# LSTM sweeps on eight cores: the change of the state formed ahead of the next chunk's input share

## What was changed

In VectorE's program of the LSTM the block that waits for the state of step s-2 and forms its change now stands ahead of the block that waits for the gates of step s and forms the input share. Operations, sizes, types and semaphores are the same. Rough steps do not reach the moved branch, since it asks for `before >= rough`; steps 26 to 51 have both blocks.

```diff
@@ dve, lstm @@
                             dve.tensor_tensor(state, l_ifo[:, i, 2, :], l_tc[:, i, :], ALU.mult).then_inc(l_h_ready, 1)
-                    if s < n:
-
-                        if k < rough:
-                            dve.wait_ge(l_ifo_ready, s + 1)
-                        else:
-                            dve.wait_ge(l_i_ready, nth(s, k0, rough))
-                        dve.wait_ge(l_g_ready, s + 1)
-                        dve.tensor_tensor(ig, ifo[:, j, 0, :], cell, ALU.mult).then_inc(l_ig_ready, 1)
                     if s >= LAG and before >= rough:
 
                         change = l_d[before % 2][:, i * CH + 1:(i + 1) * CH + 1]
...
                             dve.tensor_tensor(change, state, l_guess(i), ALU.subtract).then_inc(l_d_ready, 1)
                         else:
                             dve.tensor_copy(change, state).then_inc(l_d_ready, 1)
+                    if s < n:
+
+                        if k < rough:
+                            dve.wait_ge(l_ifo_ready, s + 1)
+                        else:
+                            dve.wait_ge(l_i_ready, nth(s, k0, rough))
+                        dve.wait_ge(l_g_ready, s + 1)
+                        dve.tensor_tensor(ig, ifo[:, j, 0, :], cell, ALU.mult).then_inc(l_ig_ready, 1)
                     if s in beside:
                         beside[s]()
```

## The program it belongs to

```python
xz = jnp.einsum('ntd,dk->ntk', x, Wx) + b
def step(carry, xz_t):
    prev_h, prev_c = carry
    z = xz_t + prev_h @ Wh
    ai, af, ao, ag = jnp.split(z, 4, axis=1)
    i, f, o = jax.nn.sigmoid(ai), jax.nn.sigmoid(af), jax.nn.sigmoid(ao)
    g = jnp.tanh(ag)
    next_c = f * prev_c + i * g
    next_h = o * jnp.tanh(next_c)
    return ((next_h, next_c), next_h)
...
x = x + attention(lstm(x))
x = x + experts(gru(x))
```

## The kernel as it stood

| what | value |
|---|---|
| time, median of 3 runs | 121.11 us (121.1 to 121.35) |
| the profiled execution's own time | 122.21 us |
| its span, slowest core (6) | 120.5 us; other cores 119.1 to 119.5 us |
| granted TensorE clock, all cores | 1.000 |
| busy share PE / DVE / ACT / POOL | 90% / 90% / 82% / 27% |
| exact scan of step 25 starts | 30.01 us |
| exact scan of step 51 starts | 52.89 us |

### Its profile

The page is one execution under the profiler, slowest core; times in us unless marked ns, Lnnn a source line. Parts: engine busy times, 40 slices in busy tenths (PEclk is TensorE's granted clock), DMA queues, the critical chain, the costliest instruction groups (busy, mean ns, idle before and its releaser), DMA issues.

```text
span 120.5 us, 3703 instructions; the slowest of 8 cores (119.1 to 120.5 us)
## 1 busy us (share of the span) xinstructions
PE 108.9 (90%) x1141; PEld 87.8 (73%) x1141; DVE 107.8 (90%) x426; ACT 98.4 (82%) x441; POOL 32.5 (27%) x91
## 2 busy tenths in 40 slices
PE   4899999999999899999998887889997999999992
PEld 1279989989656589979875444458775899988881
DVE  2796999999999999996789998999997999998883
ACT  4177999989999998997599999999986999773720
POOL 7610200000546454432500000003543454441000
PEclk9999999999999999999999999999999999999999
DMA  2527232332330000000000000000000000000001
GB/s 48 170 74 257 90 92 90 92 87 87 101 85 0 0 5 0 3 3 5 0 0 0 5 0 3 3 0 5 0 0 0 3 5 0 3 0 0 8 0 30
DMA packets 4103, 4.08 MB, mean 34 GB/s; under 512 B 232, under 2 KB 3696, under 8 KB 4080
## 3 DMA queue, kind: packets, MB, share of 16 engines
q1 hardware_dynamic: 3936, 3.74, 10.3%
q10 hardware_dynamic: 144, 0.08, 0.6%
HBM read 3.76 MB, written 0.07 MB: 32 GB/s over the span
## 4 chain that ended last, share of the span: by engine, by line
PE 38%; ACT 26%; DVE 21%; issue 7%; DMA 4%; POOL 1%; DVEq 1%; SPq 0%; ACTq 0%; POOLq 0%
PE ps L1131 37%; ACT l_tc L538 5%; DVE g_rough L966 4%; DMA wx_x<-in_wx_x 4%; ACT l_ifo L552 3%; ACT l_ifo L548 3%; DVE g_h L966 3%; DVE l_c L779 3%; ACT l_ifo L551 3%; DVE g_new L942 2%; ACT ps L544 2%; DVE ps L948 2%; ACT g_rz L603 2%; ACT g_rz L606 2%; ACT g_rz L607 2%
## 5 line engine op out<-in xcount | busy, mean ns | idle before, releaser
L488 POOL TENSOR_TENSOR l_h<-l_ifo,l_tc 128x128 f32<-128x128 f32 x26 | 12.0, 462 | 27.8 <-ACT l_tc L538 27.8
L538 ACT ACTIVATE l_tc<-l_c 128x128 f32<-128x128 f32 (+1 forms) x52 | 16.5, 316 | 0.6
L1131 PE MATMUL ps<-warm_rhs 128*128 128x256 bf16 (+2 forms) x71 | 14.6, 323 | 1.5 <-POOL warm_rhs L442 1.5
L508 POOL TENSOR_TENSOR g_rh<-g_r,g_h 128x128 f32<-128x128 f32 x24 | 11.0, 457 | 12.9 <-ACT g_r L603 12.9
L1131 PE MATMUL ps<-g_rough,gu_lead 128*128 128x128 f16 x64 | 11.1, 223 | 3.3 <-DVE g_rough L966 1.0
L966 DVE TENSOR_TENSOR_SCAN g_rough<-g_rz,g_rough,g_new 128x128 f16<-128x128 f16 x24 | 11.9, 497 | 0.6 <-ACT g_rz L607 0.3
L548 ACT ACTIVATE l_ifo<-ps 128x384 f16<-128x384 f32 x24 | 11.4, 476 | 0.0
L1131 PE MATMUL ps<-g_rh,rest 128*128 128x128 f32 x56 | 11.2, 282 | 0.0
L552 ACT ACTIVATE l_ifo<-ps 128x256 f32<-128x256 f32 x28 | 11.1, 395 | 0.0
L1131 PEld LDWEIGHTS ps<-g_rough,gu_lead 128*128 128x128 f16 x64 | 5.5, 97 | 7.5 <-DVE g_rough L966 7.1
L1131 PE MATMUL ps<-l_rough,wh_lead 128*128 128x128 f16 x96 | 10.8, 221 | 0.0
(11 more groups left out here) (207 smaller groups left out, 379.5 us busy)
## 6 DMA issues: line engine op xcount, KB each, us to landing
w<-in_W SPq DMA_DIRECT2D x8, 256.0 KB
rest<-in_rest SPq DMA_DIRECT2D x1, 768.0 KB, 4.7
wx_x<-in_wx_x SPq DMA_DIRECT2D x1, 320.0 KB, 4.0
wh<-in_Wh SPq DMA_DIRECT2D x1, 256.0 KB, 2.6
wx_x<-in_wx_x SPq DMA_DIRECT2D x1, 192.0 KB, 4.6
small<-in_small ACTq DMA_DIRECT2D x1, 80.0 KB, 3.7
out<-sums SPq DMA_DIRECT2D x1, 64.0 KB, 1.6
b<-in_b SPq DMA_DIRECT2D x1, 4.0 KB
```

What stands on the lines that cost most here:

```text
L488: pool.tensor_tensor(l_h[:, j * CH + 1:(j + 1) * CH + 1], l_ifo[:, j, 2, :], l_tc[:, j, :], ALU.mult).then_inc(l_exact_h_ready, 1)
L508: pool.tensor_tensor(g_rh[k % 2][:, j, :], g_r[:, j, :], states[:, j * CH:(j + 1) * CH], ALU.mult).then_inc(g_exact_rh_ready, 1)
L538: act.activation(tc[:, i, :], l_c[:, i * CH:(i + 1) * CH], ACT.Tanh).then_inc(l_tc_ready, 1)
L1131: return pe.matmul(out_, lhsT, rhs, start=start, stop=True, skip_group_check=True)
```

## Timing with the edit

New time over old: 1.0338, so slower.

The changed kernel takes 125.18 us (median, 125.14 to 126.31) against 121.13 us beside it: 1.0338 times as long, 95% interval 1.0309 to 1.0367, or 4.05 us slower. The forecast was 124.1 us in a range from 122.4 to 125.4.

The account below looks back on a forecast made before the run. The prediction took the two-step loop through GpSimd as the bound, growing from 1.65 to 1.99 us; 26 steps go from 22.88 to 25.7 us, with side terms +2.9 to +3.2 us, giving 124.1 us, range 122.4 to 125.4.

Parts of the forecast that it names:

- A loop of two steps through GpSimd: In the steady exact sweeps, scan, tanh, state, change, scan set the old pace: 1.65 us for two steps, 0.825 each.
- The change cannot start noticeably earlier, since the state isn't there earlier: Put first on VectorE, the change still waits for GpSimd's product, which it already follows by 0.07 us.
- The share comes behind the wait for GpSimd and lengthens the two-step loop: Behind the change, the input share comes 0.20 us later, and the scan, which reads it, starts 0.33 us after it.
- The loop becomes 1.99 us, a step 0.99: New two-step loop through GpSimd and the share: 0.51 + 0.42 + 0.53 + 0.20 + 0.33 = 1.99 us.
- VectorE's own order asks for only 0.93: VectorE's work in a step of the new order: change 0.20, share 0.33, scan about 0.40, together 0.93 us.
- The four steps with the second change add some tenths, and shrinking records take some tenths away: Steps 26 to 51: corrections to 25.7 us, with fewer engine collisions shortening records; sum +2.9 to +3.2 us.
- Nothing behind the LSTM gives it back: After the LSTM: no later part of the kernel recovers the +2.9 to +3.2 us.
- The way to the other side: If TensorE's loop bound, a change up to 0.21 us earlier per four steps saves 1.3 us: 119.8 us; faster: chance 0.04.

## Looking back

### Why the prediction was right, and which term was too small

The main cause: in the old order VectorE worked on the change of the state (l_d) while the result of the input share (i * g) was on its way to the scan that reads it. In the new order nothing stands between share and scan, and VectorE idles: the share holds the engine for 0.20 us, the scan starts 0.39 us behind its start. The forget gate, the scan's other input, had been ready for 0.54 us by then. An extra operation of 0.20 us put into that gap in all 26 steps left the time where it was to within 0.2 us (1.0335 against 1.0338 times the old kernel); the same operation added to the old order cost 3.0 us. The share's wait for the state adds to it: with that wait alone, and the order else as it was, the old kernel took 1.8 us more. Where GpSimd's product was cut to 32 of its 128 columns (which leaves part of the states out), so that no steady step waited for it, the changed kernel was still 2.8 us slower than the old one, with VectorE's own order (0.18 + 0.38 + 0.40 = 0.96 us a step against 0.825) as its limit. So either alone slows the kernel, by 1.8 and 2.8 us, and together they cost 4.05.

Point by point:

- A loop of two steps through GpSimd (scan, tanh, state, change, scan) sets the old pace: the length, 1.65 us, is right, but the old kernel's rows name another releaser. ScalarE, core 6:

```profile
38.43 0.30 ACT L544 ACTIVATE ps<-ps 128x128 f32<-128x128 f32 x1
38.63 0.30 ACT L551 ACTIVATE l_ifo<-ps 128x128 f32<-128x128 f32 x1
38.78 0.41 ACT L552 ACTIVATE l_ifo<-ps 128x256 f32<-128x256 f32 x1
39.04 0.35 ACT L538 ACTIVATE l_tc<-l_c 128x128 f32<-128x128 f32 x1
```

  ScalarE's four operations of a step follow one another without a gap, from tanh (38.22) to tanh (39.04) in 0.82 us. The input gate (L551) ends at 38.93 and the share starts at 38.96, 0.03 us later. The change follows the share by 0.21 us, the same distance (0.20 to 0.21) as in the kernel whose share already waits for the product, and 0.07 us behind the product's end, where a wait that the product really ends leaves 0.03 (the share in that kernel). So in the old order the product came just in time, by about 0.04 us, and ScalarE's order was the tighter limit. No run tested this reading. That the forecast didn't suffer from it is luck: in the new order, which it was worked out for, every second change does wait for the product.
- "The change cannot start noticeably earlier, since the state isn't there earlier": right. It starts 0.03 to 0.06 us behind the end of GpSimd's product, in the old order 0.07.
- The share comes behind the wait for GpSimd and lengthens the two-step loop: right. With only this wait moved ahead of the share, and the order else kept, the loop went from 1.65 to 1.80 us and the kernel took 123.1 us, 1.8 us more; 0.45 of that lie in the first of the 26 steps.
- The loop becomes 1.99 us, a step 0.99: the trace has 2.00 and, in the 21 steps with nothing extra, 0.99. Two of its terms were off and cancelled in the main: tanh to product is 0.38 rather than 0.42 us, and share to scan 0.39 rather than 0.33. That the sum still comes out within 0.01 us is luck. The second was taken from a rough step, whose scan starts 0.04 us behind the share's end; the exact share's follows after 0.10 us. The rough share is written to SBUF in fp16 and the exact one to PSUM in fp32; which of the two makes the difference wasn't tried.
- "VectorE's own order asks for only 0.93": too low, by the same term. Where nothing else held it, it took 0.95 to 0.97 us (0.90 to 0.91 in the step of each four whose scan starts from zero and is shorter), so it stands almost level with the loop. The short GpSimd product therefore gave back only about 1.2 us, and about 0.5 of that in one step.
- The four steps with the second change add some tenths, and shrinking records take some tenths away: this is the step that failed, the mis-sized term. With 26 x 0.99 = 25.7 us as the base, the sum should have had a further 1.25 us: 0.8 from the four steps in which VectorE also forms a second change, l_all_d (4.78 us together, where four plain steps are 3.96) and 0.5 from the first step (1.49 us), of which 0.3 because a preparation step of the biases met GpSimd's product and took 0.57 us instead of 0.28. The second change was no new cost: in the old order those four steps took 4.35 us, where four plain ones took 3.33. Records did shrink (the tanh from 0.35 to 0.31 us), but this is the 0.04 us between tanh and product that the longer way from share to scan had already used up, so nothing of it was left to take off 0.99. The stretch took 26.99 us instead of about 26, the kernel 125.18 us instead of 124.1.
- "Nothing behind the LSTM gives it back": right. The stretch grew by 4.11 us and the kernel by 4.05.
- The way to the other side, a loop through TensorE in which an earlier change saves time, had its condition unmet: the old kernel's rows, core 6, show slack in it.

```profile
38.68 0.40 PE L1131 MATMUL ps<-l_d,wh_lead 128*128 128x128 bf16 x4
...
39.26 0.30 ACT L544 ACTIVATE ps<-ps 128x128 f32<-128x128 f32 x1
```

  The matmuls of the change end at 39.08 (an end that the profile models), and the tanh gate starts 0.18 us later. With the change put behind the scan it started 0.03 us behind them. There another loop closed through TensorE (change, matmuls, gates, share, scan, change), with 2.01 us for two steps, and that kernel took 126.27 us.

### What to carry to other kernels

In a program that an engine runs in order, as VectorE does here, an independent operation between a producer and its consumer need not be in the way; it can hide the time until the producer's result is there. Before moving one forward, ask when its own input arrives: if that doesn't come earlier, the move gains nothing and uncovers the gap behind it. When several chains lie within some per cent of each other, count what each asks for in the new order. Count the one-off and side operations step by step too: here five of the 26 steps held 1.3 us beyond the plain pace, and the forecast fell short by 1.1.

### What the runs showed of the hardware

VectorE starts an independent 128-column operation about 0.20 us behind one whose record is 0.28 us long, but the scan that waits for the share's result in PSUM starts 0.38 to 0.39 us behind it, 0.10 us after the record's end. It depends on the pair and not on how full the engine is: a third operation fitted into the gap at no cost in all steps but one.

The preparation step of the biases, a VectorE operation with two SBUF inputs, took 0.28 us in the old kernel, where it started 0.11 us ahead of a GpSimd product that also reads SBUF. In the changed kernel the product had started 0.03 us ahead of it, and it took 0.57 us. Two more kernels move it further into the product. With the extra operation in the old order (core 7) it starts 0.09 us behind the product's start, with the extra operation in the new order (core 1) 0.22 us:

```profile
30.50 0.46 POOL L489 TENSOR_TENSOR l_h<-l_ifo,l_tc 128x128 f32<-128x128 f32 x1 [0.41 <-ACT l_tc L539]
...
30.59 0.52 DVE L866 TENSOR_TENSOR bias_parts<-bias_rest,bias_parts 32x129 bf16<-32x129 f32 x1
```

```profile
31.26 0.46 POOL L489 TENSOR_TENSOR l_h<-l_ifo,l_tc 128x128 f32<-128x128 f32 x1 [0.41 <-ACT l_tc L539]
...
31.48 0.38 DVE L866 TENSOR_TENSOR bias_parts<-bias_rest,bias_parts 32x129 bf16<-32x129 f32 x1
```

The later it starts, the shorter it is (0.57, 0.52, 0.38 us), and in all three it ends 0.14 to 0.15 us behind the product's end, which fits an operation that is held until the product is done. With the product cut to 32 columns and started behind it, it took 0.28 us again. The Trainium skill, "SBUF — State Buffer", section "Who interferes with whom", says that a VectorE instruction with two SBUF inputs contends with a GpSimd instruction that reads SBUF, that the ports they share are an exclusive lock, and that the order of issue decides who blocks. The trace agrees for VectorE as the second (0.57, 0.52 and 0.38 us). For GpSimd as the second it doesn't show a full block: in the old kernel the product took 0.49 us instead of the usual 0.46, though VectorE's operation went on for 0.17 us of it; spans of GpSimd are rough in this profile.
